# A graph layer on one core: how many edge groups fetch their node rows through TensorE, and who makes the one-hots

## The chip, the core and the metric

The kernel runs on one core of one Trainium2 chip. A core has TensorE (matrix products, PE in the profile), VectorE (DVE), ScalarE (ACT), GpSimd (POOL), SyncE (SP), which here only starts transfers, and 16 DMA engines. The metric is device microseconds for one execution; lower is better.

## The reference

One layer of a graph network over 6250 nodes and 200000 edges, 128 channels, fp32:

```python
h = relu(layernorm(x))
e = concat([h[src], edge_attr], axis=1) @ w1.T + b1          # 200000 x 128
e = elu(batchnorm(e))                                        # over all edges
agg = segment_sum(e, dst, 6250) / max(count(dst), 1)
out = elu(batchnorm(concat([h, agg], axis=1) @ w2.T + b2))
return x + out
```

The edges come sorted by `dst`; `src` is random.

## The kernel before

The product with `w1` is split: a table `p = h @ w1a.T` is made once for all nodes (49 tiles of 128) and written to memory (`p_dram`), and each edge adds the row `p[src]` to its own `edge_attr @ w1b.T`. Edges are handled in groups of 512 (128 partitions x 4); there are 391 groups, the last one short. The first loop, one step per group, is where the change lies. Three groups make a chunk, 130 chunks in all, for the loads of edges and the stores of results.

A step n of the first loop, on the engines:
- SP loads the edges of a chunk (L443), and stores the finished values `z` of a chunk to memory (L453), after the wait `z_complete`.
- TensorE transposes the edges of group n+1 (`turn_edges`, L793), does the one-hot pairs of the step (`pick_rows`, L832 and L833), counts edges per node (L841), multiplies the group's edges by the weights into a product bank (`product`, L801 and L805), and adds the four gathered blocks by transposes into the same bank (`add_gathered`, L820).
- ScalarE copies the transposed edges out of PSUM (`keep_eT`, L1002) and saves the result with the bias (`keep_z`, L1011).
- VectorE makes the one-hots of step n+1 (`match_nodes`, L1176), the counts and the batch statistics (L1166).
- GpSimd gathers: for a regular group four indirect DMAs (`gather`, L652), each fetching one row of `p` for 128 edges, into one of 12 slots. It may run between 9 and 12 regular groups ahead of TensorE.

Two ways relieve GpSimd of gathers. A *picked* group (33 of them, steps 25 to 377 by eleven) isn't gathered: its rows of `p` are made by TensorE as products of the table with one-hots. The table is held in SBUF as two parts, `p_high` and `p_low`, whose sum is exact; for each of the 49 table tiles VectorE compares the source numbers of the 512 edges (spread over the partitions in PSUM, `src_bank`) with the tile's node numbers, and TensorE accumulates two products (a *pair*) in the pick bank. The 49 one-hots of a picked group are spread over the steps before it by `blocks_of`, and pass through a ring of 8 lines. The sources come by `load_sources` (SP) and `spread_sources` (ScalarE, L1017). And for 15 *row groups* (`BY_ROWS`) one of the four columns is fetched row by row by SP (`fetch_rows`, L491): register loads of node numbers (L486), and 128 copies of 512 bytes, 16 in each chunk, in two halves, one before and one after the store of `z`.

PSUM has eight banks: two for transposed edges, two product banks (`z_bank`, used in turn), one pick bank, two for sources, one for counts. Steps 0 to 13 also split the table into its parts (`split_low` on VectorE, `split_high` on ScalarE, one piece of seven tiles every second step).

After the loop come a second loop over the edges (batch norm, elu, sums over windows of nodes; L687, L869, L1044, L1272, L880) and the node stage. The change doesn't touch them.

Of the kernel before, what the change touches and what calls it, by code (L numbers as in the profile page):

```python
# [47 lines left out]
ACT_TILES = 3  # L48
GAP = 11
RING = 8  # L50
HIGH_BITS = -4096
EDGE_BANKS = 2
# [18 lines left out]
def gnn_kernel(nc, x, src, dst, edge_attr, w1, b1, bn1_w, bn1_b, w2, b2, bn2_w, bn2_b, out):  # L71
# [18 lines left out]
    TAIL_E = TAIL_ROWS * K  # L90
    SPLIT_STEPS = 2 * LTURNS
    PICKED = range(SPLIT_STEPS + GAP, LOOPED, GAP)
# [11 lines left out]
    def regular_to(n):  # L104

        return n - picked_to(n)

    REGULAR_GROUPS = [n for n in range(GROUPS) if n not in PICKED]
# [38 lines left out]
    with ExitStack() as ctx:  # L147
# [151 lines left out]
        src_ready = sem("src_ready")  # L299
        node_hot_ready = sem("node_hot_ready")  # L300
        abs_out = sem("abs_out")
# [114 lines left out]
        def _(sp):  # L416
# [45 lines left out]
            def load_sources(j):  # L462

                n = PICKED[j]
                wait(sp, src_ready, j)
                sp.dma_start(src_all, src[n * GE:(n + 1) * GE].partition_broadcast(P)).then_inc(src_row_in, 16)

            row_src = src[0:FULL * GE].rearrange("(g p k) -> g k p", p=P, k=K)

            def load_row_indices(f):  # L470

                sp.dma_start(row_idx[:, f % 2, :], row_src[BY_ROWS[f]:BY_ROWS[f] + 1, ROW_K, :],
                             allow_slow_non_contiguous=True).then_inc(row_idx_in[f % 2], 16)

            def fetch_rows(c, half):
# [5 lines left out]
                if first == 0:  # L481
                    sp.wait_ge(p_out, 16 * LTURNS)
                    sp.wait_ge(row_idx_in[f % 2], 16 * (f // 2 + 1))
                    if f >= 2:
                        sp.wait_ge(q_ready, BY_ROWS[f - 2] + 1)
                _, nodes = nc.values_load_multi_w_load_instructions(  # L486
                    row_idx[0:1, f % 2, first:first + ROW_BATCH], engines=(mybir.EngineType.SP,), min_val=0, max_val=N - 1,
                    skip_runtime_bounds_check_because="node numbers are below N")
                for i, node in enumerate(nodes):
                    p = first + i  # L490
                    sp.dma_start(win_rows[p:p + 1, f % 2, :], p_dram[ds(node, 1), :]).then_inc(rows_in[f % 2], 16)  # L491
                if part == ROW_CHUNKS - 1 and half == 1 and f + 2 < len(BY_ROWS):
                    load_row_indices(f + 2)
# [241 lines left out]
        def _(pe):  # L735
# [61 lines left out]
            def product(n):  # L797
                edges = K * rows_of(n)
                pe.wait_ge(eT_ready, n + 1)
                if n in PICKED:  # L800
                    pe.matmul(pick_bank[:, 0:edges], wT[:, 1, :], t_buf[:, n % NPS, 0:edges], start=False, stop=True).then_inc(q_ready, 1)  # L801
                else:
                    r = regular_to(n)
                    wait(pe, q_saved, r - 1)
                    pe.matmul(z_bank[r % 2][:, 0:edges], wT[:, 1, :], t_buf[:, n % NPS, 0:edges], start=True, stop=False)  # L805

            def add_gathered(n):

                r = regular_to(n)
                rows = rows_of(n)  # L810
                missing = sum(1 for g in BY_ROWS if g <= n and regular_to(g) % U == r % U)
                pe.wait_ge(g_in[r % U], 16 * (K * (r // U + 1) - missing))
                if n in BY_ROWS:
                    f = BY_ROWS.index(n)
                    pe.wait_ge(rows_in[f % 2], 16 * P * (f // 2 + 1))
                for k in range(K):
                    gathered = g_buf[0:rows, r % U, k * C:(k + 1) * C]
                    if n in BY_ROWS and k == ROW_K:
                        gathered = win_rows[0:rows, f % 2, :]
                    last = pe.matmul(z_bank[r % 2][:, k * rows:(k + 1) * rows], gathered, ident[0:rows, 0:rows],  # L820
                                     start=False, stop=(k == K - 1), is_transpose=True)
                last.then_inc(q_ready, 1)

            def pick_rows(order, j, a):

                if a == 0:
                    wait(pe, picked_saved, j)
                pe.wait_ge(node_hot_ready, order + 1)
                if order == 0:
                    pe.wait_ge(low_ready, LTURNS)  # L830
                    pe.wait_ge(high_ready, LTURNS)
                pe.matmul(pick_bank, p_high[:, a, :], node_hot[order % RING], start=(a == 0), stop=False)  # L832
                last = pe.matmul(pick_bank, p_low[:, a, :], node_hot[order % RING], start=False, stop=False)  # L833
                last.then_inc(node_hot_used, 1)
# [126 lines left out]
        def _(act):  # L961
# [42 lines left out]
            def keep_z(n):  # L1004
# [4 lines left out]
                wait(act, z_counted, n - EB + 1)  # L1009
                bank, saved = (pick_bank, picked_saved) if n in PICKED else (z_bank[regular_to(n) % 2], q_saved)  # L1010
                act.activation(z_buf[:, n % EB, 0:edges], bank[:, 0:edges], ACT.Identity, bias=vecs[:, 5:6]).then_inc(saved, 1)  # L1011

            def spread_sources(j):

                act.wait_ge(src_row_in, 16 * (j + 1))
                wait(act, node_hot_ready, (j - 1) * NT)
                act.activation(src_bank[j % 2].rearrange("p (k g) -> p k g", k=K), src_all.rearrange("p (g k) -> p k g", k=K), ACT.Copy).then_inc(src_ready, 1)  # L1017

# [84 lines left out]
        def _(dve):  # L1103
# [64 lines left out]
            def match_nodes(order, j, a):  # L1168

                if a == 0:  # L1170
                    dve.wait_ge(src_ready, j + 1)
# [3 lines left out]
                wait(dve, node_hot_used, order - RING + 1)  # L1175
                dve.tensor_scalar(node_hot[order % RING], src_bank[j % 2], node_id[:, a:a + 1], None, ALU.is_equal).then_inc(node_hot_ready, 1)  # L1176

# [49 lines left out]
            for n in range(GROUPS + 1):  # L1227
# [6 lines left out]
                if n > 0:  # L1234
                    statistics(n - 1)
                if n < SPLIT_STEPS and n % 2 == 0:
                    split_low(n // 2)
                if n == LOOPED:
# [205 lines left out]
```

## Time and profile before

| | us |
|---|---|
| median of 3 runs | 2342.85 (2340.69 to 2343.63) |
| profiled execution, own time | 2348.8 |
| its span, first to last instruction | 2347.0 |

| engine | busy us | share |
|---|---|---|
| TensorE matmul | 2083.0 | 89% |
| TensorE weight load | 1501.4 | 64% |
| VectorE | 1962.6 | 84% |
| ScalarE | 814.7 | 35% |
| GpSimd | 1622.6 | 69% |

The first loop ends at about 1829 us of the span. The profile is one execution; durations and starts in it are of that execution, and the median of the timed runs stands a little beside it. Busy time is what the profile counts as work; register, semaphore and DMA-issuing instructions are not in it. Matmuls are pipelined, so the durations of matmuls overlap: how long a piece of TensorE's work takes is read from the distance between starts. The idle time that stands behind a group is that of its engine right before it, with what ended it; "issue" means that nothing the profile shows was waited for.

### The profile page before, as it was taken

What the parts mean: (1) busy time and instruction counts of PE and PEld (TensorE: products, weight loads), DVE (VectorE), ACT (ScalarE), POOL (GpSimd) and SP (SyncE); (2) the same over time, 40 slices, a digit from 0 to 9 for tenths busy, and PEclk for the clock granted to TensorE, in tenths of its full rate; (3) what the DMA queues carried; (4) which work ended last, traced back from release to release, by engine and by line L of the source; (5) the groups of instructions that cost most, each with busy time, mean ns of one, the idle gap of its engine ahead of it and who ended that gap; (6) DMA issues with size and microseconds to landing.
All of it is one profiled execution on the core that took longest, in us unless ns stands there. A gap on an engine that the chain in (4) does not pass through costs nothing.

```text
span 2347.0 us, 50356 instructions
## 1 busy us (share of the span) xinstructions
PE 2083.0 (89%) x13765; PEld 1501.4 (64%) x13765; DVE 1962.6 (84%) x3807; ACT 814.7 (35%) x1301; POOL 1622.6 (69%) x1673
## 2 busy tenths in 40 slices
PE   6599989899989899899898998999895799999996
PEld 5366666666666666666566666666663588888873
DVE  6489888889888889888898888888884688888886
ACT  5322222222222222223222222222222455555554
POOL 5777777777777777777777777777777455555543
PEclk8799999999999999999999999999997899999997
DMA  7545555555555555555555555555554777777641
GB/s 201 172 152 183 179 180 166 177 169 182 178 179 166 173 183 174 177 173 172 179 180 170 179 167 178 179 183 166 175 165 148 245 248 247 250 242 253 240 153 55
DMA packets 176479, 430.76 MB, mean 184 GB/s; under 512 B 36298, under 2 KB 64330, under 8 KB 176279
## 3 DMA queue, kind: packets, MB, share of 16 engines
q1 hardware_dynamic: 130648, 335.39, 41.5%
q0 software_dynamic: 45344, 92.86, 14.9%
q8 instruction: 76, 1.25, 0.2%
q14 instruction: 123, 1.01, 0.1%
q10 hardware_dynamic: 288, 0.26, 0.0%
HBM read 318.71 MB, written 109.66 MB: 183 GB/s over the span
## 4 chain that ended last, share of the span: by engine, by line
POOL 53%; PE 20%; issue 18%; DMA 4%; DVE 2%; DVEq 1%; ACT 1%; POOLq 0%; SPq 0%; ACTq 0%
POOL edge_buf L652 52%; PE ps L869 7%; PE ps L880 6%; DMA edge_buf<-p_table,src_idx 3%; PE ps L890 2%; POOL edge_buf L687 1%; PE ps L832 1%; PE ps L833 1%; DVEq L1283 1%; PE ps L820 1%; PE ps L805 1%; PE ps L944 1%; PE ps L945 0%; PE ps L793 0%; DVE edge_buf L1107 0%
## 5 line engine op out<-in xcount | busy, mean ns | idle before, releaser
L652 POOL DMA_INDIRECT edge_buf<-p_table,src_idx x1417 | 1351.7, 954 | 442.2 <-issue 427.0
L1011 ACT ACTIVATE edge_buf<-ps,vecs 128x512 f32<-128x512 f32 x391 | 269.1, 688 | 1277.2 <-PE ps L820 1236.2
L1176 DVE TENSOR_SCALAR node_hot_c<-ps,node_id 128x512 fp32r<-128x512 f32 x606 | 424.4, 742 | 28.0 <-PE ps L833 27.4
L1176 DVE TENSOR_SCALAR node_hot_a<-ps,node_id 128x512 fp32r<-128x512 f32 x607 | 424.9, 742 | 18.8 <-PE ps L833 12.1
L820 PEld LDWEIGHTS ps<-ident,edge_buf 128*128 128x128 f32 x1417 | 169.9, 144 | 420.3 <-DMA edge_buf<-p_table,src_idx 320.7
L805 PE MATMUL ps<-edge_buf,wT 128*128 128x512 f32 x716 | 404.7, 648 | 0.0
L820 PE MATMUL ps<-ident,edge_buf 128*128 128x128 f32 x1417 | 228.2, 285 | 181.9 <-DMA edge_buf<-p_table,src_idx 181.5
L687 POOL TENSOR_SCALAR edge_buf<-edge_buf,bn_k 128x1024 f32<-128x1024 f32 x196 | 234.5, 1197 | 210.5 <-PE ps L869 194.2
L1166 DVE BATCH_NORM_STATS2 stats<-edge_buf 128x6 f32<-128x512 f32 x384 | 262.8, 685 | 122.7 <-ACT edge_buf L1011 122.7
L1176 DVE TENSOR_SCALAR node_hot_b<-ps,node_id 128x512 fp32r<-128x512 f32 x404 | 287.3, 742 | 20.2 <-PE ps L833 20.0
L1044 ACT ACTIVATE edge_buf<-ps,minus_one 128x1024 f32<-128x1024 f32 x196 | 218.1, 1113 | 196.3 <-PE ps L869 196.3
L832 PE MATMUL ps<-node_hot_c,p_high 128*128 128x512 f32 x606 | 252.4, 416 | 4.1 <-ACT edge_buf L1011 4.1
L832 PE MATMUL ps<-node_hot_a,p_high 128*128 128x512 f32 x607 | 251.3, 414 | 3.5 <-ACT edge_buf L1011 3.4
L1272 DVE SCALAR_TENSOR_TENSOR edge_buf<-edge_buf,ps 128x1024 f32<-128x1024 f32 x196 | 237.7, 1213 | 17.3 <-issue 9.2
L793 PE MATMUL ps<-ident,edge_buf 128*128 128x128 f32 x1564 | 243.4, 280 | 0.6 <-DVE flag L1150 0.6
L833 PE MATMUL ps<-node_hot_c,p_low 128*128 128x512 f32 x606 | 241.1, 398 | 0.0
L833 PE MATMUL ps<-node_hot_a,p_low 128*128 128x512 f32 x607 | 240.0, 395 | 0.0
L1002 ACT ACTIVATE edge_buf<-ps 128x512 f32<-128x512 f32 x391 | 230.6, 590 | 4.5 <-PE ps L793 4.4
L869 PE MATMUL ps<-ident,edge_buf 128*128 128x128 f32 x1564 | 208.4, 277 | 13.7 <-POOL edge_buf L687 9.6
L880 PE MATMUL ps<-edge_buf,one_hot 128*64 128x128 f32 x3128 | 215.3, 280 | 0.4 <-ACT win_rows L1052 0.4
L793 PEld LDWEIGHTS ps<-ident,edge_buf 128*128 128x128 f32 x1564 | 192.1, 146 | 20.0 <-issue 19.0
L869 PEld LDWEIGHTS ps<-ident,edge_buf 128*128 128x128 f32 x1564 | 172.8, 142 | 28.2 <-POOL edge_buf L687 15.8
(118 smaller groups left out, 2379.7 us busy)
## 6 DMA issues: line engine op xcount, KB each, us to landing
edge_buf<-in_edge_attr SPq DMA_DIRECT2D x130, 768.0 KB
z_edges<-edge_buf SPq DMA_DIRECT2D x130, 768.0 KB
edge_buf<-z_edges SPq DMA_DIRECT2D x130, 768.0 KB, 4.3
win_rows<-p_table SPq DMA_DIRECT2D x1920, 0.5 KB
edge_buf<-p_table,src_idx POOLq DMA_INDIRECT x1417
w_all<-in_src SPq DMA_DIRECT2D x33, 256.0 KB
p_table<-x_sb SPq DMA_DIRECT2D x7, 448.0 KB, 2.8
agg<-inverse_counts SPq DMA_DIRECT2D x31, 101.0 KB, 5.0
```

The lines of the kernel that those rows point to most:

```text
L652: pool.indirect_dma_start(out=g_buf[0:rows, r % U, k * C:(k + 1) * C], out_offset=None, in_=p_dram[:, :], in_offset=bass.IndirectOffsetOnA ...
L687: pool.tensor_scalar(f_buf[:, f:f + 2, :].rearrange("p a b -> p (a b)")[:, 0:cols], zi_buf[:, 2 * q:2 * q + 2, :].rearrange("p a b -> p (a ...
L793: last = pe.transpose(edge_bank[n % EDGE_BANKS][:, k * rows:(k + 1) * rows], e_buf[0:rows, n % EB, k * C:(k + 1) * C], ident[0:rows, 0:rows])
L805: pe.matmul(z_bank[r % 2][:, 0:edges], wT[:, 1, :], t_buf[:, n % NPS, 0:edges], start=True, stop=False)
L820: last = pe.matmul(z_bank[r % 2][:, k * rows:(k + 1) * rows], gathered, ident[0:rows, 0:rows], start=False, stop=(k == K - 1), is_transpos ...
L832: pe.matmul(pick_bank, p_high[:, a, :], node_hot[order % RING], start=(a == 0), stop=False)
L833: last = pe.matmul(pick_bank, p_low[:, a, :], node_hot[order % RING], start=False, stop=False)
L869: last = pe.transpose(pair_bank[q % 2][0:rows, g, k * C:(k + 1) * C], f_buf[:, f + g, k * rows:(k + 1) * rows], ident[:, :])
L880: last = pe.matmul(ps[g * HALF:(g + 1) * HALF, 4, 0:C], one_hot[0:rows, q % NPS, g, k, :], m_buf[0:rows, q % NPS * 2 + g, k * C:(k + 1) * ...
L1011: act.activation(z_buf[:, n % EB, 0:edges], bank[:, 0:edges], ACT.Identity, bias=vecs[:, 5:6]).then_inc(saved, 1)
L1166: dve.bn_stats(own, z_buf[:, n % EB, 0:K * rows_of(n)]).then_inc(z_counted, 1)
L1176: dve.tensor_scalar(node_hot[order % RING], src_bank[j % 2], node_id[:, a:a + 1], None, ALU.is_equal).then_inc(node_hot_ready, 1)
```

## The change

Picked groups come every nine steps instead of eleven, from step 16 to 376: 41 instead of 33, and their one-hots are spread over nine steps, the picked one among them. There are two pick banks and one product bank. Of the 49 one-hots of a picked group ScalarE makes 12 (a = 2, 6, ..., 46), as `relu(1 - abs(node - source))` in two activations from a 16-bit copy of the sources in SBUF, which it makes itself; VectorE makes the other 37. The table is split in steps 0 to 6. Row groups are 20 instead of 15: their 128 rows are fetched in 6 chunks (21 or 22 rows each) instead of 8, and the node numbers of a chunk are loaded into registers in one request, before the store.

```diff
-GAP = 11
+GAP = 9
+BY_ACT = range(2, 49, 4)
-    SPLIT_STEPS = 2 * LTURNS
+    SPLIT_STEPS = LTURNS
     PICKED = range(SPLIT_STEPS + GAP, LOOPED, GAP)
 def blocks_of(step):
-                if g - (GAP - 1) + a * (GAP - 1) // NT == step]
-    ROW_CHUNKS = 8
-    ROW_BATCH = P // (2 * ROW_CHUNKS)
+                if g - (GAP - 1) + a * GAP // NT == step]
+    ROW_CHUNKS = 6
+    ROW_FIRST = [P * part // ROW_CHUNKS for part in range(ROW_CHUNKS + 1)]
...
+        src_16 = [t_buf[:, NPS, b * (GE // 2):(b + 1) * (GE // 2)].bitcast(I16) for b in range(2)]
-        z_bank = [ps[:, 2 + 2 * b, :] for b in range(2)]
-        pick_bank = ps[:, 3, :]
+        z_bank = ps[:, 2, :]
+        pick_bank = [ps[:, 3 + b, :] for b in range(2)]
 def fetch_rows(c, half):
-                first = (part * 2 + half) * ROW_BATCH
+                first, end = ROW_FIRST[part:part + 2]
+                middle = (first + end) // 2
+                if half == 0:
...
+                    _, row_nodes[c] = nc.values_load_multi_w_load_instructions(
+                        row_idx[0:1, f % 2, first:end], engines=(mybir.EngineType.SP,), ...)
+                for p in range(first, middle) if half == 0 else range(middle, end):
+                    sp.dma_start(win_rows[p:p + 1, f % 2, :], p_dram[ds(row_nodes[c][p - first], 1), :]).then_inc(rows_in[f % 2], 16)
 def product(n):
-                    wait(pe, q_saved, r - 1)
+                    wait(pe, q_saved, r)
 def pick_rows(order, j, a):
                 if a == 0:
-                    wait(pe, picked_saved, j)
-                pe.wait_ge(node_hot_ready, order + 1)
+                    wait(pe, picked_saved, j - 1)
+                if a in BY_ACT:
+                    pe.wait_ge(node_hot_act, matched_by_act(order) + 1)
+                else:
+                    pe.wait_ge(node_hot_dve, matched_by_dve(order) + 1)
 def spread_sources(j):                                    # ScalarE
...
                 act.activation(src_bank[j % 2]..., rows, ACT.Copy).then_inc(src_ready, 1)
+                act.activation(src_16[j % 2]..., rows, ACT.Copy).then_inc(src_16_ready, 1)
+            def match_nodes(order, j, a):                 # ScalarE
+                if a not in BY_ACT:
+                    return
+                i = matched_by_act(order)
+                act.wait_ge(src_16_ready, j + 1)
+                if i == 0:
+                    act.wait_ge(abs_out, 16)
+                wait(act, node_hot_used, order - RING + 1)
+                line = node_hot[order % RING]
+                act.activation(line, src_16[j % 2], ACT.Abs, bias=node_id[:, a:a + 1], scale=-1.0).then_inc(node_far, 1)
+                act.wait_ge(node_far, i + 1)
+                act.activation(line, line, ACT.Relu, bias=1.0, scale=-1.0).then_inc(node_hot_act, 1)
             for n in range(GROUPS):                       # ScalarE's loop
                 if n + 1 < GROUPS:
                     keep_eT(n + 1)
+                for block_next in blocks_of(n + 1):
+                    match_nodes(*block_next)
                 keep_z(n)
-                if n < SPLIT_STEPS and n % 2 == 1:
-                    split_high(n // 2)
+                if n < SPLIT_STEPS:
+                    split_high(n)
 def match_nodes(order, j, a):                             # VectorE
+                if a in BY_ACT:
+                    return
```

## Rows read from the trace of the kernel before

**Rows 1.** The chain that ended last: shares of the span by engine, by line.
```profile
POOL 53%; PE 20%; issue 18%; DMA 4%; DVE 2%; DVEq 1%; ACT 1%; POOLq 0%; SPq 0%; ACTq 0%
POOL edge_buf L652 52%; PE ps L869 7%; PE ps L880 6%; DMA edge_buf<-p_table,src_idx 3%; PE ps L890 2%; POOL edge_buf L687 1%; PE ps L832 1%; PE ps L833 1%; DVEq L1283 1%; PE ps L820 1%; PE ps L805 1%; PE ps L944 1%; PE ps L945 0%; PE ps L793 0%; DVE edge_buf L1107 0%
```
**Rows 2.** Groups of instructions: count, busy us, mean ns, idle time before.
```profile
L652 POOL DMA_INDIRECT edge_buf<-p_table,src_idx x1417 | 1351.7, 954 | 442.2 <-issue 427.0
L1011 ACT ACTIVATE edge_buf<-ps,vecs 128x512 f32<-128x512 f32 x391 | 269.1, 688 | 1277.2 <-PE ps L820 1236.2
...
L1002 ACT ACTIVATE edge_buf<-ps 128x512 f32<-128x512 f32 x391 | 230.6, 590 | 4.5 <-PE ps L793 4.4
```
**Rows 3.** Stretch 160 to 1750: L652 alone, then L1176 (VectorE's one-hots).
```profile
160.00:1750.00 1590.00, 1203.83 (x1267) 0.99 0.54 175
...
160.00:1750.00 1590.00, 1065.57 (x1569) 0.99 0.54 175
```
**Rows 4.** The chain in time: start us, us, what.
```profile
39.55 1.24 POOL edge_buf L652
...
97.19 4.88 DMA edge_buf<-p_table,src_idx
...
1822.23 6.69 DMA edge_buf<-p_table,src_idx
```
**Rows 5.** Stretches: length, busy PE, PEld, DVE, ACT, POOL, granted clock, DMA.
```profile
80.00:110.00 30.00, 19.59 (x84) 12.20 (x84) 11.21 (x22) 10.87 (x16) 22.92 (x24) 0.66 0.46 146
...
500.00:1000.00 500.00, 454.00 (x2496) 317.10 (x2496) 439.40 (x825) 140.62 (x232) 378.61 (x399) 0.99 0.54 175
1000.00:1500.00 500.00, 453.20 (x2482) 315.47 (x2480) 440.24 (x825) 139.98 (x230) 378.58 (x399) 0.99 0.55 175
...
160.00:1750.00 1590.00, 1445.88 (x7940) 1010.38 (x7939) 1398.39 (x2625) 447.25 (x737) 1203.83 (x1267) 0.99 0.54 175
```
**Rows 6.** Waits: us in total, times, longest.
```profile
PE ps L820 <- DMA edge_buf<-p_table,src_idx: 181.5, 126, 5.6
...
PE ps L832 <- ACT edge_buf L1011: 10.2, 30, 0.3
```
**Rows 7.** TensorE in order of time, two steps: start us, us.
```profile
163.68 0.60 PE L820 MATMUL ps<-ident,edge_buf 128*128 128x128 f32 x4
164.12 0.60 PE L793 MATMUL ps<-ident,edge_buf 128*128 128x128 f32 x4
...
165.03 0.39 PE L832 MATMUL ps<-node_hot_a,p_high 128*128 128x512 f32 x1
...
166.43 0.39 PE L832 MATMUL ps<-node_hot_b,p_high 128*128 128x512 f32 x1
...
168.39 0.60 PE L793 MATMUL ps<-ident,edge_buf 128*128 128x128 f32 x4
...
1762.69 0.60 PE L793 MATMUL ps<-ident,edge_buf 128*128 128x128 f32 x4
...
1765.21 0.60 PE L793 MATMUL ps<-ident,edge_buf 128*128 128x128 f32 x4
```
**Rows 8.** ScalarE's groups by form: busy us, mean ns, idle.
```profile
L1017 ACT ACTIVATE ps<-w_all 128x512 f32<-128x512 int32 x33 | 35.8, 1086 | 0.0
...
L1092 ACT ACTIVATE edge_buf<-hT,bn_k 128x512 f32 x8 | 6.4, 798 | 0.0
...
L975 ACT ACT_TABLE_LOAD x1 | 1.3, 1283 | 1.7 <-PEq L1433 1.7
```
**Rows 9.** DMA issues.
```profile
win_rows<-p_table SPq DMA_DIRECT2D x1920, 0.5 KB
```
**Rows 10.** SP's queue in order of time, one chunk.
```profile
902.81 0.41 SPq L443 DMA_DIRECT2D edge_buf<-in_edge_attr  x1
904.14 3.14 SPq L491 DMA_DIRECT2D win_rows<-p_table  x8
913.49 0.37 SPq L453 DMA_DIRECT2D z_edges<-edge_buf  x1
915.16 3.19 SPq L491 DMA_DIRECT2D win_rows<-p_table  x8
```
**Rows 11.** SP: the register loads of L486, and its wait before storing.
```profile
L486 SPq TENSOR_LOAD <-row_idx x240: 687/822/1206, 60.1 to 1683.1; - x120
...
SPq L453 <- ACT edge_buf L1011: 483.6, 115, 15.6
```

More of the change, by code:

```diff
@@ L106, in regular_to, with matched_by_act, matched_by_dve @@
         return n - picked_to(n)
+    def matched_by_act(order):
+        j, a = divmod(order, NT)
+        return j * len(BY_ACT) + sum(1 for b in BY_ACT if b < a)
+    def matched_by_dve(order):
+        return order - matched_by_act(order)
     REGULAR_GROUPS = [n for n in range(GROUPS) if n not in PICKED]
@@ L299, in gnn_kernel @@
         src_ready = sem("src_ready")
-        node_hot_ready = sem("node_hot_ready")
+        src_16_ready = sem("src_16_ready")
+        node_hot_dve = sem("node_hot_dve")
+        node_hot_act = sem("node_hot_act")
+        node_far = sem("node_far")
         abs_out = sem("abs_out")
@@ L465, in load_sources @@
                 wait(sp, src_ready, j)
+                wait(sp, src_16_ready, j)
                 sp.dma_start(src_all, src[n * GE:(n + 1) * GE].partition_broadcast(P)).then_inc(src_row_in, 16)
@@ L473, in load_row_indices @@
                              allow_slow_non_contiguous=True).then_inc(row_idx_in[f % 2], 16)
+            row_nodes = {}
             def fetch_rows(c, half):
@@ L479, in fetch_rows @@
                     return
-                first = (part * 2 + half) * ROW_BATCH
[L481 to L491, printed above, removed]
+                first, end = ROW_FIRST[part:part + 2]
+                middle = (first + end) // 2
+                if half == 0:
+                    if part == 0:
+                        sp.wait_ge(p_out, 16 * LTURNS)
+                        sp.wait_ge(row_idx_in[f % 2], 16 * (f // 2 + 1))
+                        if f >= 2:
+                            sp.wait_ge(q_ready, BY_ROWS[f - 2] + 1)
+                    _, row_nodes[c] = nc.values_load_multi_w_load_instructions(
+                        row_idx[0:1, f % 2, first:end], engines=(mybir.EngineType.SP,), min_val=0, max_val=N - 1,
+                        skip_runtime_bounds_check_because="node numbers are below N")
+                for p in range(first, middle) if half == 0 else range(middle, end):
+                    sp.dma_start(win_rows[p:p + 1, f % 2, :], p_dram[ds(row_nodes[c][p - first], 1), :]).then_inc(rows_in[f % 2], 16)
                 if part == ROW_CHUNKS - 1 and half == 1 and f + 2 < len(BY_ROWS):
@@ L819, in add_gathered @@
                         gathered = win_rows[0:rows, f % 2, :]
-                    last = pe.matmul(z_bank[r % 2][:, k * rows:(k + 1) * rows], gathered, ident[0:rows, 0:rows],
+                    last = pe.matmul(z_bank[:, k * rows:(k + 1) * rows], gathered, ident[0:rows, 0:rows],
                                      start=False, stop=(k == K - 1), is_transpose=True)
@@ L831, in pick_rows @@
                     pe.wait_ge(high_ready, LTURNS)
-                pe.matmul(pick_bank, p_high[:, a, :], node_hot[order % RING], start=(a == 0), stop=False)
-                last = pe.matmul(pick_bank, p_low[:, a, :], node_hot[order % RING], start=False, stop=False)
+                pe.matmul(pick_bank[j % 2], p_high[:, a, :], node_hot[order % RING], start=(a == 0), stop=False)
+                last = pe.matmul(pick_bank[j % 2], p_low[:, a, :], node_hot[order % RING], start=False, stop=False)
                 last.then_inc(node_hot_used, 1)
@@ L1009, in keep_z @@
                 wait(act, z_counted, n - EB + 1)
-                bank, saved = (pick_bank, picked_saved) if n in PICKED else (z_bank[regular_to(n) % 2], q_saved)
+                bank, saved = (pick_bank[PICKED.index(n) % 2], picked_saved) if n in PICKED else (z_bank, q_saved)
                 act.activation(z_buf[:, n % EB, 0:edges], bank[:, 0:edges], ACT.Identity, bias=vecs[:, 5:6]).then_inc(saved, 1)
@@ L1015, in spread_sources @@
                 act.wait_ge(src_row_in, 16 * (j + 1))
-                wait(act, node_hot_ready, (j - 1) * NT)
-                act.activation(src_bank[j % 2].rearrange("p (k g) -> p k g", k=K), src_all.rearrange("p (g k) -> p k g", k=K), ACT.Copy).then_inc(src_ready, 1)
+                wait(act, node_hot_dve, matched_by_dve((j - 1) * NT))
+                wait(act, node_far, matched_by_act((j - 1) * NT))
+                rows = src_all.rearrange("p (g k) -> p k g", k=K)
+                act.activation(src_bank[j % 2].rearrange("p (k g) -> p k g", k=K), rows, ACT.Copy).then_inc(src_ready, 1)
+                act.activation(src_16[j % 2].rearrange("p (k g) -> p k g", k=K), rows, ACT.Copy).then_inc(src_16_ready, 1)
+            def match_nodes(order, j, a):
[10 more added lines that the diff above has]
+                act.activation(line, line, ACT.Relu, bias=1.0, scale=-1.0).then_inc(node_hot_act, 1)
             def split_high(i):
@@ L1235, in _ @@
                     statistics(n - 1)
-                if n < SPLIT_STEPS and n % 2 == 0:
-                    split_low(n // 2)
+                if n < SPLIT_STEPS:
+                    split_low(n)
                 if n == LOOPED:
```

6 lines of the change are left out of this document (3 added, 3 removed).

## The prediction, as it stood before the result

> **What bounds the kernel now.** Read the chain of waits first: 52% of the span lies on one line, the gather that GpSimd issues [rows 1], and 18% more is its "issue" time. The table of groups says why: 1417 gathers are busy 1351.7 us and the 442.2 us of idle time before them is "issue" for 427.0 [rows 2], so GpSimd waits for nobody. The stretch view gives the pitch: 1267 gathers in 1590 us [rows 3], 1.2549 us each, busy and gap together. They run from 39.55 to 1822.23 [rows 4] (1782.68 us over 1416 pitches, 1.259 each; the first are a little slower), and the last one's data is waited for over 6.69 us [rows 4]. So the first loop ends at 1829 us, and the rest (windows and node stage, some 518 us) isn't touched by the diff. In the same stretch TensorE is busy 1445.9 of 1590 us, VectorE 1398.4, ScalarE 447.3 [rows 5]. TensorE's idle time belongs to late gathers: 181.5 us against 10.2 us for the bank of the picked group [rows 6]. The kernel is bound by the number of gathers, with TensorE close behind; ScalarE is the engine with room.
>
> **Terms of the change.**
>
> 1. Gathers. Picked groups go from 33 to 41 (steps 16 to 376 by nine), so 350 groups are gathered instead of 358; 20 of them, not 15, get one of their four columns by row copies. Gathers: 4 x 350 - 20 = 1380, against 4 x 358 - 15 = 1417. 37 fewer x 1.2549 = **46.4 us** off GpSimd. Its last issue moves to about 1822.2 - 46.4 = 1775.8, and the last data to 1782.5.
>
> 2. TensorE. It gets 8 x 49 = 392 more one-hot pairs. Three pairs take 166.43 - 165.03 = 1.40 us, so 0.467 each [rows 7], and 183 us more work, in an engine that had about that much idle or waiting. A step of five pairs takes 168.39 - 164.12 = 4.27 us [rows 7]; without pairs, 4.27 - 5 x 0.467 = 1.935; the gathered transposes in it are 164.12 - 163.68 = 0.44 [rows 7]. Nine steps after the change: 8 x 1.935 + (1.935 - 0.44) + 49 x 0.467 = 39.86 us, 4.43 a step. GpSimd in nine steps: eight groups of four less half a gather (one row group in 18 steps) = 31.5 x 1.2549 = 39.5, 4.39 a step. So in the steps with picking TensorE is now slightly the slower, and falls behind by 0.04 x 360 = 14 us, some three groups; the 12 gather slots let GpSimd be at least nine ahead, so it isn't held up. In the first 16 steps (no picked group) and the last 14, GpSimd needs 5.02 us a step and TensorE waits for it or catches up: a late step without pairs is 1765.21 - 1762.69 = 2.52 us [rows 7].
> TensorE's own path: step 16 starts not before its gathers, 39.55 + 64 x 1.27 + 4.88 of landing = 126 [rows 4]; 126 + 360 x 4.43 + 14 x 2.52 = 1756 us. GpSimd's is 1782.5. So GpSimd still ends last, by 26 us. The point from which TensorE decides is a step of (1782.5 - 126 - 35) / 360 = **4.50 us**; the point at which nothing is won, (1829 - 161) / 360 = **4.63 us**. Each 0.1 us a step above 4.50 costs 36 us.
> The granted clock is 0.99 in the stretch [rows 5]; that is the 2.4 GHz level with short falls to 1.2 GHz, 1% of 4.43, 0.04 a step: 4.47, still under 4.50. The Trainium skill ("TensorE: Matmul & The Clock Gate", Part 1) says that idleness throttles and activity releases; by that rule the 0.99 would go up, since the waits for gathers shrink. I don't count it.
>
> 3. Double pick bank. It takes away the wait of the first pair for the saving of the picked group, 10.2 us in all [rows 6]. That was beside GpSimd's time and brings nothing by itself; in the sum of 4.43 it isn't contained either.
>
> 4. Single product bank. The product of step n+1 now waits for the saving of n. Saving takes 0.688 us [rows 2] and starts right after the transposes; between it and the next product TensorE has 0.36 us of edge transposes, 5.4 pairs (2.5 us) and the counts: about 3 us of cover. It costs nothing as long as ScalarE is there in time; in the last 14 steps without pairs about 0.3 us shows in each, 4 us in a path with 26 to spare.
>
> 5. ScalarE. One-hots: 41 x 12 = 492, each two dependent activations. From above for one: 798 ns, the form that reads SBUF with two per-partition operands; from below 590 ns, PSUM without a bias [rows 8, 2]; I take 0.70 for the first (one bias, 688 ns in PSUM [rows 2]) and 0.65 for the second, 0.05 for the semaphore between: 1.40 us, bounds 1.2 and 1.7. The copy of the sources into 16 bits is a second 1.086 us [rows 8] each nine steps. A step: 0.590 + 0.688 + 1.33 x 1.40 + 2.17 / 9 = 3.38 us (3.1 to 3.8) of 4.43. Order within a step, from the end of the gathered transposes at 0: saving until 0.8, edge copy until 1.4, one or two one-hots until 2.8 or 4.2; they are wanted from 4.9 on. In the step with two source copies the one-hots of the step after next are late by 2.2 us, but that step (a from 39 to 43) has only one, ready at 5.0 and wanted at its fourth pair, 6.5. No wait arises. If it did, it would stand in front of the saving and then of the product (item 4).
> The Trainium skill ("ScalarE: Activation LUTs", Rules for kernel authors) says to put relu and the like on VectorE rather than ScalarE. The row of VectorE's one-hot supports it per piece, 0.68 us [rows 3] against my 1.40. By the rule the edit is a loss of 0.7 us per one-hot, but on an engine with 72% idle time.
>
> 6. VectorE. One-hots 41 x 37 = 1517 instead of 1617, at 1065.57 / 1569 = 0.679 us [rows 3]: 68 us less. Per step in the picking region: (1398.4 - 1065.6) / 352 steps = 0.95 for the rest, + 4.11 x 0.679 = 3.74 us of 4.43. Not a bound. Without the ScalarE share it would be 5.44 x 0.679 + 0.95 = 4.64, just over the point of no gain: items 1 and 5 need each other.
>
> 7. SP's queue. 2560 row copies instead of 1920 [rows 9]; eight take 3.19 us with 7 pitches, 0.42 each [rows 10]. A chunk of three steps now has 21.3, not 16: 8.9 us, plus edges 0.41 and store 0.37 [rows 10], sources and indices 0.25 on the mean, plus the register loads. A load for eight rows is 822 ns [rows 11] and 915.16 - 913.86 = 1.30 with its surroundings [rows 10]. The change makes one request for 21 or 22 values: 1.3 us if one load does it, 3.9 if it is split by eights. Sum 11.2 to 13.8 us, of 3 x 4.43 = 13.3. Today SP waits 483.6 us for the savings [rows 11], so there is room for the lower value; I take 12. The loads move to the half before the store, where it stood idle (from 907.3 to 913.5 [rows 10]); after the store come 10.7 copies without a load, 4.4 us, as long as today's 1.30 + 3.19. Next edges are so issued 1 to 2 us late, as today, four steps (18 us) ahead of use. Cost zero; at the upper end 0.5 us a chunk over 120 chunks, 60 us, of which the lead of the edges takes about 18 and GpSimd's surplus over TensorE 26: 16 us.
>
> 8. Split in seven steps. The same seven pieces, one each step. In the steps 3 to 15 TensorE and VectorE wait for gathers anyway. Picking starts at step 8, not 15, partly at the 1.2 GHz level (granted clock 0.66 from 80 to 110 us [rows 5]), a few us in TensorE's path, which has 26.
>
> **Sum.** The profiled execution took 2348.8 us (span 2347.0, 1.8 around it); 2348.8 - 46.4 = 2302.4. The median of the runs is 5.95 lower: 2296.5. The two paths now lie 10 to 26 us apart, and early in the picking, where TensorE has no lead to lose, late landings hit both; I add 5. Forecast **2301 us**.
>
> **Rivals.**
> A. TensorE takes over. Steps of 4.50 to 4.62 instead of 4.43 to 4.47. For it: TensorE busy 1446 of 1590 already, and before the change a step that follows a wait is dearer. Against: undisturbed steps are all 4.27 for five pairs. At 4.56 the loop ends at 1803, 21 us later: 2317 to 2320. Sign: waits for gathers nearly vanish, GpSimd waits for TensorE.
> B. SP becomes the bound (item 7, loads split by eights): 16 us beyond the cover, up to 30 if the landing of the edges uses up part of the lead; 2315 to 2330. For it: the arithmetic of the upper bound; against: 483.6 us of waits.
> C. Slower. ScalarE is the bound, since the one-hot pair is dearer than any row bears out, and the saving of the only product bank stands behind it. It decides from 1.28 + 0.24 + 1.33 x = 4.50, x = 2.24 us; no gain at 2.34; at 2.6 the step is 4.98 and the loop ends at 126 + 1793 + 35 = 1954, so 2470; at 2.45 it is 4.78 and 2395. Against: 798 ns is the dearest single form of this size. What could do it is a table load before each function (1.283 us [rows 8]); today's Identity, Copy, Relu and Exp need one in the whole kernel [rows 8]. The skill ("ScalarE: Activation LUTs", Table sets) has relu and abs in every set, which agrees with that as far as Relu goes; Abs is in no row.
> D. The change does less than it says: GpSimd's pitch grows, as more row copies and ScalarE's traffic slow it. 0.034 us a gather would eat all; the pitch is 500 / 399 = 1.253 in two stretches alike [rows 5]. It gives 2335 to 2345.
>
> **How the numbers follow.** Forecast 0.56 (its own range 2293 to 2309), A 0.20, B 0.09, C 0.08, D and unforeseen ties 0.07 (of which about half under no gain). What a measurement of this kernel can tell from no change is 0.2%, 4.7 us. Faster: 0.56 + 0.20 + 0.09 + 0.02 = 0.87; same 0.04; slower 0.09. Range: floor 2290 (46.4 plus a few us of better clock), up to 2328, which takes in A and most of B and leaves out C and D, 0.15.
>
> **What would show it.** GpSimd: x1380, pitch 1.25, no waits for TensorE over a few us, last issue at about 1776. TensorE: waits for gathers in the picking steps far below 181.5 us, five-pair steps still 4.27, no wait of the product for ScalarE. ScalarE: two forms of 0.6 to 0.75 us, x492 each, one table load. SP: waits for the savings down from 483.6 to 150 to 300 us, no wait of the edge transposes for edges. Wrong if GpSimd waits for TensorE by tens of us (A), if edges come late (B), if pairs wait for ScalarE (C).

## The result, and the profile after

The changed kernel takes **2438.33 us** (median of 4 runs, 2434.47 to 2441.4) against 2342.89: a ratio of 1.0404, 95% interval 1.0391 to 1.0417. It is 95 us slower, where 42 us faster was forecast. The profiled execution has a span of 2434.8 us.

The chain that ended last has changed its owner. It was GpSimd's gather and its issue time [rows 1]; now (shares of the span by engine, then by line):

```profile
PE 43%; SPq 36%; issue 10%; DMA 5%; POOL 2%; DVE 2%; ACT 1%; DVEq 0%; POOLq 0%; ACTq 0%
SPq L508 22%; SPq L504 11%; PE ps L900 8%; PE ps L889 7%; PE ps L852 7%; PE ps L853 7%; PE ps L822 4%; DMA edge_buf<-in_edge_attr 4%; PE ps L810 3%; POOL edge_buf L669 2%; PE ps L837 2%; PE ps L910 2%; SPq L456 1%; SPq L466 1%; PE ps L818 1%
```

L508 is SP's row copies, L504 its register loads, and what they delay is the load of edges. 36% of the span hangs on a queue that computes nothing. The waits say the same from the other side (us in total, times, longest; L810 are the edge transposes, L837 the gathered ones):

```profile
POOL edge_buf L669 <- PE ps L837: 146.0, 47, 8.5
...
PE ps L810 <- DMA edge_buf<-in_edge_attr: 99.2, 49, 4.6
ACT edge_buf L1031 <- DMA z_edges<-edge_buf: 96.9, 28, 6.5
...
PE ps L837 <- DMA edge_buf<-p_table,src_idx: 9.6, 6, 2.7
...
PE ps L822 <- ACT edge_buf L1031: 5.4, 9, 2.2
```

TensorE's waits for gathers shrank from 181.5 us [rows 6] to 9.6, as forecast. In their place TensorE waits for edges (99.2), ScalarE waits until a chunk of results has been stored (96.9), and GpSimd, which waited for nobody, waits for TensorE (146.0). The product's wait for the single bank is 5.4 us. The stretch of [rows 5], with the same columns, has less of everything but ScalarE and TensorE, and the clock is lower:

```profile
160.00:1750.00 1590.00, 1494.30 (x7992) 1081.34 (x7993) 1261.19 (x2328) 1003.37 (x1600) 1113.27 (x1176) 0.97 0.50 164
```

1176 gathers instead of 1267 were issued in it. SP's queue in order of time, to be read beside [rows 10] (start us, us, what):

```profile
905.23 0.41 SPq L456 DMA_DIRECT2D edge_buf<-in_edge_attr  x1
910.33 4.30 SPq L508 DMA_DIRECT2D win_rows<-p_table  x10
914.74 0.37 SPq L466 DMA_DIRECT2D z_edges<-edge_buf  x1
915.30 5.09 SPq L508 DMA_DIRECT2D win_rows<-p_table  x11
920.44 0.41 SPq L456 DMA_DIRECT2D edge_buf<-in_edge_attr  x1
925.72 4.38 SPq L508 DMA_DIRECT2D win_rows<-p_table  x11
930.20 0.36 SPq L480 DMA_DIRECT2D w_all<-in_src  x1
930.65 0.38 SPq L466 DMA_DIRECT2D z_edges<-edge_buf  x1
931.22 5.44 SPq L508 DMA_DIRECT2D win_rows<-p_table  x11
936.70 0.55 SPq L486 DMA_DIRECT2D row_idx<-in_src  x1
937.59 0.41 SPq L456 DMA_DIRECT2D edge_buf<-in_edge_attr  x1
939.91 3.99 SPq L508 DMA_DIRECT2D win_rows<-p_table  x10
```

In this stretch the queue has no idle place left. Between a load of edges and the first copy lies the register load: from 905.64 to 910.33 it is 4.69 us, from 920.85 to 925.72 4.87 us, but from 938.00 to 939.91 only 1.91 us. Read over the whole loop, the gap runs about 1.9, 4.7, 4.9, 1.8, 4.7, 4.9 through all 120 chunks. The six parts of a row group begin at rows 0, 21, 42, 64, 85 and 106: short gaps belong to 0 and 64. The load instruction itself (ns min/median/max), and SP's wait before storing, which was 483.6 us [rows 11]:

```profile
L504 SPq TENSOR_LOAD <-row_idx x120: 1587/4476/4699, 59.3 to 1799.2; - x120
...
SPq L466 <- ACT edge_buf L1031: 61.1, 11, 16.2
```

Before the change two loads of eight took about 0.72 us (after a load of edges) and 1.10 us (after a store); now one load of 21 values takes 4.48 us where the start is unlucky, and one of 22 takes 4.67. A chunk, measured over 100 of them, lasts (1653.07 - 190.26) / 100 = 14.63 us in the queue; it was 13.54.

### The profile page after: what moved, and what is told of

Its sections match the earlier page's. It is cut to its first block, busy times and chain, and to the rows that moved or that the text cites. A ratio compares the mean times of both kernels' runs of the same rounds, so it can differ in the third digit from the quotient of the medians.

```text
span 2434.8 us, 55129 instructions
## 1 busy us (share of the span) xinstructions
PE 2247.8 (92%) x14517; PEld 1665.1 (68%) x14517; DVE 1932.2 (79%) x3707; ACT 1477.2 (61%) x2334; POOL 1582.8 (65%) x1636
## 4 chain that ended last, share of the span: by engine, by line
PE 43%; SPq 36%; issue 10%; DMA 5%; POOL 2%; DVE 2%; ACT 1%; DVEq 0%; POOLq 0%; ACTq 0%
SPq L508 22%; SPq L504 11%; PE ps L900 8%; PE ps L889 7%; PE ps L852 7%; PE ps L853 7%; PE ps L822 4%; DMA edge_buf<-in_edge_attr 4%; PE ps L810 3%; POOL edge_buf L669 2%; PE ps L837 2%; PE ps L910 2%; SPq L456 1%; SPq L466 1%; PE ps L818 1%
## 5 line engine op out<-in xcount | busy, mean ns | idle before, releaser
L669 POOL DMA_INDIRECT edge_buf<-p_table,src_idx x1380 | 1309.8, 949 | 562.4 <-issue 406.2
L1217 DVE TENSOR_SCALAR node_hot_a<-ps,node_id 128x512 fp32r<-128x512 f32 x568 | 409.5, 746 | 121.6 <-PE ps L853 117.9
L1217 DVE TENSOR_SCALAR node_hot_c<-ps,node_id 128x512 fp32r<-128x512 f32 x567 | 409.0, 746 | 114.6 <-PE ps L853 112.4
L810 PE MATMUL ps<-ident,edge_buf 128*128 128x128 f32 x1564 | 245.7, 281 | 99.9 <-DMA edge_buf<-in_edge_attr 99.2
L852 PE MATMUL ps<-node_hot_a,p_high 128*128 128x512 f32 x754 | 319.2, 423 | 0.0
L852 PE MATMUL ps<-node_hot_c,p_high 128*128 128x512 f32 x753 | 317.6, 422 | 0.0
L837 PEld LDWEIGHTS ps<-ident,edge_buf 128*128 128x128 f32 x1380 | 174.1, 142 | 198.1 <-issue 181.8
L853 PE MATMUL ps<-node_hot_c,p_low 128*128 128x512 f32 x753 | 305.2, 405 | 0.0
L853 PE MATMUL ps<-node_hot_a,p_low 128*128 128x512 f32 x754 | 305.1, 405 | 0.0
L810 PEld LDWEIGHTS ps<-ident,edge_buf 128*128 128x128 f32 x1564 | 187.8, 145 | 133.6 <-DMA edge_buf<-in_edge_attr 114.5
L889 PE MATMUL ps<-ident,edge_buf 128*128 128x128 f32 x1564 | 209.4, 278 | 12.9 <-POOL edge_buf L704 6.6
L837 PE MATMUL ps<-ident,edge_buf 128*128 128x128 f32 x1380 | 210.0, 275 | 9.6 <-DMA edge_buf<-p_table,src_idx 9.6
L852 PE MATMUL ps<-node_hot_b,p_high 128*128 128x512 f32 x502 | 210.5, 419 | 0.0
```

The lines of the kernel that those rows point to most:

```text
L669: pool.indirect_dma_start(out=g_buf[0:rows, r % U, k * C:(k + 1) * C], out_offset=None, in_=p_dram[:, :], in_offset=bass.IndirectOffsetOnA ...
L810: last = pe.transpose(edge_bank[n % EDGE_BANKS][:, k * rows:(k + 1) * rows], e_buf[0:rows, n % EB, k * C:(k + 1) * C], ident[0:rows, 0:rows])
L837: last = pe.matmul(z_bank[:, k * rows:(k + 1) * rows], gathered, ident[0:rows, 0:rows], start=False, stop=(k == K - 1), is_transpose=True)
L852: pe.matmul(pick_bank[j % 2], p_high[:, a, :], node_hot[order % RING], start=(a == 0), stop=False)
L853: last = pe.matmul(pick_bank[j % 2], p_low[:, a, :], node_hot[order % RING], start=False, stop=False)
L889: last = pe.transpose(pair_bank[q % 2][0:rows, g, k * C:(k + 1) * C], f_buf[:, f + g, k * rows:(k + 1) * rows], ident[:, :])
```

## The experiments

Ten kernels ran. The kernel before, timed beside them, had medians of 2344.0 to 2344.7 us. Theory L: the start address of a register load decides what it costs, and by that SP's queue became the bound. The starts are counted in values of 4 bytes from the start of the row of indices. Rivals: the number of values in a load (N), the number of copies, or the new wait structure between TensorE and ScalarE.

**e1_aligned.** The changed kernel; only the starts of the parts move.

```diff
-    ROW_FIRST = [P * part // ROW_CHUNKS for part in range(ROW_CHUNKS + 1)]
+    ROW_FIRST = [0, 24, 40, 64, 88, 104, 128]
```

> Changed kernel with one edit: the six parts of a row group's 128 rows begin at rows 0, 24, 40, 64, 88, 104 instead of 0, 21, 42, 64, 85, 106, so that each register load starts at a multiple of eight values. Theory L (the load's start address decides: in the changed kernel the loads from rows 0 and 64 leave gaps of 1.9 us, those from 21, 42, 85, 106 gaps of 4.7 to 4.9): all loads take at most 1.8 us, SP's chunk falls from 14.63 us to about 12.6, SP waits again for the savings, and the kernel takes 2298 to 2320 us. Theory N (the number of values in one load decides): the four loads of 24 take 4.5 us and more, and the time stays at 2420 to 2450.

Measured: **2288.88 us**, ratio 0.9764 (0.9747 to 0.9782). The load, SP's wait before storing, and TensorE in the middle of the loop (busy PE, PEld, DVE, ACT, POOL, granted clock):

```profile
L504 SPq TENSOR_LOAD <-row_idx x120: 1157/1609/1741, 60.0 to 1639.6; - x120
...
SPq L466 <- ACT edge_buf L1031: 178.1, 91, 16.0
...
500.00:1500.00 1000.00, 1000.00 (x5526) 727.39 (x5526) 873.26 (x1610) 691.33 (x1106) 756.71 (x799) 1.00 0.54 180
...
PE ps L837 <- DMA edge_buf<-p_table,src_idx: 16.2, 11, 4.6
```

No load takes over 1.74 us, though four of six bring 24 values. SP has 178 us to wait again, and the kernel is 149 us faster than the changed one with the same instructions in number and kind: theory L holds, N falls. A chunk lasts (1508.82 - 180.73) / 100 = 13.28 us, 4.43 a step, the figure of item 2. TensorE is busy without a gap for 1000 us at a clock of 1.00. The queue's own work in a chunk was expected at 12.6 us; now it waits for the engines, and a chunk lasts as long as three steps of TensorE. The time lies below the expected range, 2298 to 2320, which went by a forecast that this kernel beats.

**e4_round_down.** More values, but an aligned start: the same copies, and each load begins at the multiple of eight below.

```diff
+                    start = first // 8 * 8
                     _, row_nodes[c] = nc.values_load_multi_w_load_instructions(
-                        row_idx[0:1, f % 2, first:end], ...)
+                        row_idx[0:1, f % 2, start:end], ...)
...
-  row_nodes[c][p - first]
+  row_nodes[c][p - first // 8 * 8]
```

> Changed kernel; the same 21 or 22 copies in the same chunks, but each load starts at the multiple of eight at or below the first row and so brings up to 26 values, the first of them unused. Theory L: loads of 26 take 2 us at most, SP's chunk about 12.7, 2298 to 2320 us. Theory N: more values, so loads of 4.5 to 5.5 us, 2440 to 2480 us.

Measured: 2292.4 us (0.9756 to 0.9793), again below the expected range. All 120 loads, then one of those that bring 26 values:

```profile
L505 SPq TENSOR_LOAD <-row_idx x120: 1588/1631/2065, 58.3 to 1641.9; - x120
...
L505 SPq TENSOR_LOAD <-row_idx x1: 2033/2033/2033, 314.5 to 314.5; - x1
```

The median, 1.63 us, is that of the loads of 21 and 24 values; the 26 values from row 16 take 2.03 us, where the 21 from row 21 took 4.48. More values in less than half the time, with the same copies: it is the start alone.

**e2_fetch_as_before.** The changed kernel with the row fetches of the kernel before: `ROW_CHUNKS = 8`, loads of eight values in each half, 15 row groups.

```diff
-    ROW_CHUNKS = 6
+    ROW_CHUNKS = 8
+    ROW_BATCH = P // (2 * ROW_CHUNKS)
...
+                first = (part * 2 + half) * ROW_BATCH
+                _, nodes = nc.values_load_multi_w_load_instructions(
+                    row_idx[0:1, f % 2, first:first + ROW_BATCH], ...)
...
```

> Changed kernel with the row fetches of the kernel before (8 chunks for a row group, 15 row groups, two loads of eight values), everything else of the change kept. If SP's row fetches are the whole loss, gathers are 1385, SP's chunk needs about 10 us, and the forecast's sum holds but for 5 gathers: 2303 to 2320 us. If TensorE's path (single product bank, ScalarE's one-hots) has a part in the loss, 2330 to 2400, with GpSimd waiting for TensorE by tens of us and no waits for edges.

Measured: 2297.62 us (0.978 to 0.9823), with SP waiting for the savings as long as it used to:

```profile
SPq L466 <- ACT edge_buf L1029: 486.2, 130, 15.6
```

Bank layout, ScalarE's one-hots, the split and the spacing of nine have no part in the loss. The time lies 5 us below the lower end of what was expected.

**e3_old_with_new_fetch.** The reverse: the kernel before with the changed row fetches only.

```diff
-    ROW_CHUNKS = 8
-    ROW_BATCH = P // (2 * ROW_CHUNKS)
+    ROW_CHUNKS = 6
+    ROW_FIRST = [P * part // ROW_CHUNKS for part in range(ROW_CHUNKS + 1)]
...
(fetch_rows as in the change)
```

> Kernel before with the row fetches of the changed one alone (6 chunks, 20 row groups, one load of 21 or 22 values in the first half); groups, banks, split and one-hots as before; 1412 gathers. If SP is the cause: chunk of SP 14.6 us against 13.5 that GpSimd sets, 120 of them, less the lead of the edges: 80 to 120 us slower, 2420 to 2460. If the new wait structure (TensorE, ScalarE) is the cause: 5 gathers fewer, 2335 to 2345.

Measured: 2428.43 us, ratio 1.0357 (1.0335 to 1.0379). Its load, and the wait of the edge transposes (busy us, mean ns, then idle before):

```profile
L490 SPq TENSOR_LOAD <-row_idx x120: 1587/4473/4697, 58.8 to 1790.3; - x120
...
L796 PE MATMUL ps<-ident,edge_buf 128*128 128x128 f32 x1564 | 254.4, 288 | 169.5 <-DMA edge_buf<-in_edge_attr 168.9 <-DVE flag L1153 0.6
```

The same load price, and TensorE waits 169 us for edges. The row fetches alone cost 84 us in a kernel whose other parts are as before. A chunk lasts 14.6 us here too: both kernels go at the pace of SP's queue, which is why they end within 10 us of each other.

**e10_old_aligned_twenty.** e3 with the six starts of e1; nothing else differs.

> Kernel before with the changed one's row fetches (6 chunks, 20 row groups, one load a chunk), but parts beginning at 0, 24, 40, 64, 88, 104. Only the starts of the loads differ from the kernel that took 2428.4 us. Theory: the whole loss goes, and 5 gathers fewer are left, 2335 to 2342 us. Rival (the number of copies has a part in the loss): 2345 to 2420.

Measured: 2338.74 us, ratio 0.9976 (0.9966 to 0.9987). SP waits again, and the last gather is issued at 1810.83 instead of 1822.23 [rows 4]:

```profile
SPq L453 <- ACT edge_buf L1014: 188.8, 73, 15.6
...
1810.83 0.90 POOL L655 DMA_INDIRECT edge_buf<-p_table,src_idx  x1 [0.30 <-issue]
```

With 20 row groups and aligned loads the kernel before gets 5.6 us from five gathers fewer. The 640 additional copies cost nothing by themselves.

**e5_multiples_of_4.** How coarse must the start be? Changed kernel with

```diff
+    ROW_FIRST = [0, 20, 44, 64, 84, 108, 128]
```

> Changed kernel with the parts of a row group's rows beginning at 0, 20, 44, 64, 84, 108: all multiples of four values (16 bytes), four of the six not multiples of eight. Seen so far: slow from 21, 42, 85, 106, fast from multiples of eight. If a start on 32 bytes is what counts, the loads from 20, 44, 84, 108 take 4.2 to 5.1 us and the kernel 2430 to 2450 us; if 16 bytes are enough, all take 1.2 to 1.8 us and the kernel 2285 to 2295.

Measured: 2293.59 us (0.9761 to 0.9794).

```profile
L504 SPq TENSOR_LOAD <-row_idx x120: 1357/1396/1659, 60.2 to 1641.7; - x120
```

Starts on 16 bytes are fast. 42 and 106, which are 8 bytes off such a start, and 21 and 85, 4 bytes off, were slow. So a start on a multiple of 16 bytes is enough, and one of 8 bytes isn't.

**e7_old_shifted.** The price of bad starts where SP has room: kernel before, batches at 0, 7, 15, 23, ...

```diff
-                first = (part * 2 + half) * ROW_BATCH
+                batch = part * 2 + half
+                first, end = batch * ROW_BATCH - (batch > 0), (batch + 1) * ROW_BATCH - (batch < 2 * ROW_CHUNKS - 1)
```

> Kernel before with one edit: the 16 batches of a row group begin at 0, 7, 15, 23, ... instead of 0, 8, 16, ..., so 15 of 16 loads of eight values start off the multiple of eight. Theory: a load off it takes 0.21 us per value, 1.6 to 1.9 us instead of 0.82, 240 x about 0.9 = 215 us more work in SP's queue, which waits 483.6 us for the savings: SP waits about 270 us, the time stays within 2340 to 2350. Rival (a slow load hurts by itself, wherever SP has room, by late copies or stores): 2360 or more.

Measured: 2345.19 us, ratio 1.0003 (0.9994 to 1.0013).

```profile
L487 SPq TENSOR_LOAD <-row_idx x240: 1099/2480/4039, 59.1 to 1682.1; - x120
...
SPq L453 <- ACT edge_buf L1012: 134.7, 54, 15.6
```

The time stays, SP's wait goes from 483.6 us [rows 11] to 134.7. The price was underrated: 349 us less waiting, not 215. The forecast of 1.6 to 1.9 us a load holds for the loads that follow a load of edges; those that follow a store are dearer, and already were before the change. One load of eight of each kind, in the kernel before (L486) and here (L487):

```profile
L486 SPq TENSOR_LOAD <-row_idx x1: 715/715/715, 402.9 to 402.9; - x1
L486 SPq TENSOR_LOAD <-row_idx x1: 1037/1037/1037, 396.6 to 396.6; - x1
...
L487 SPq TENSOR_LOAD <-row_idx x1: 1863/1863/1863, 403.3 to 403.3; - x1
L487 SPq TENSOR_LOAD <-row_idx x1: 3186/3186/3186, 409.8 to 409.8; - x1
```

Over all of them the medians are 0.72 and 1.10 us before, 1.86 and 3.31 here. Why a load is dearer behind a store is open. In the changed kernel no load stands there.

**e8_sixteen_shifted.** Slow loads in front of the store, but a smaller sum: changed kernel with 16 rows a chunk.

```diff
-    ROW_CHUNKS = 6
-    ROW_FIRST = [P * part // ROW_CHUNKS for part in range(ROW_CHUNKS + 1)]
+    ROW_CHUNKS = 8
+    ROW_FIRST = [0, 15, 31, 47, 63, 79, 95, 111, 128]
```

> Changed kernel with 8 chunks for a row group (15 row groups, 1385 gathers) and one load a chunk before the store, at 0, 15, 31, 47, ..., 111: slow loads as in the changed kernel, but 16 values and 16 copies. SP's chunk: 16 x 0.42 + 3.4 + 0.3 + 1.0 = 11.4 us, under TensorE's 13.3. Theory (only the sum of SP's work in a chunk decides): 2292 to 2305 us, as with the old fetches (2297.6). Rival (the slow load in front of the store delays the stores and so ScalarE and TensorE even below the sum): 2320 or more.

Measured: 2295.45 us (0.978 to 0.9813).

```profile
L504 SPq TENSOR_LOAD <-row_idx x120: 1548/3472/3690, 60.6 to 1641.9; - x120
...
SPq L466 <- ACT edge_buf L1031: 228.3, 125, 15.6
...
L504 SPq TENSOR_LOAD <-row_idx x1: 1571/1571/1571, 382.1 to 382.1; - x1
```

A load of 3.47 us in seven chunks of eight costs nothing, as the chunk's sum stays under 13.3 us. It is the sum that decides, not the place. Beside 4.48 for 21 values it also gives the price of a value at a bad start: (4.476 - 3.472) / 5 = 0.20 us. The last line is a load from row 0, of only 15 values: it takes 1.57 us, though 16 values from an aligned start take 1.16 in e1. An estimate that puts these loads in one row: each costs about 0.3 us and 0.2 us a step, where a step is four values from an aligned start on, and a single value at a bad start or where fewer than four are left. Sixteen aligned values are four steps (1.16 us), 20 are five (1.38), 24 are six (1.61), 15 are three and three, six (1.57), 26 are six and two, eight (2.03); 16 at a bad start are sixteen (3.47). No run was made for this rule; it is read from loads that happened to be there.

**e6_no_scalar_hots.** Does VectorE need ScalarE's help? e1 with

```diff
-BY_ACT = range(2, 49, 4)
+BY_ACT = ()
```

> Aligned version (parts at 0, 24, 40, 64, 88, 104) with no one-hots made by ScalarE: VectorE makes all 49. The prediction's item 6 makes a step 5.44 x 0.679 + 0.95 = 4.64 us on VectorE against 4.43 on TensorE: 360 x 0.21 = 76 us more than the aligned version's 2289, 2350 to 2370, TensorE waiting for one-hots. If instead the work of VectorE isn't a bound by itself, or ScalarE's one-hots cost as much as they take off, 2285 to 2310.

Measured: 2336.92 us, ratio 0.9967 (0.9957 to 0.9977); the same columns as above:

```profile
160.00:1700.00 1540.00, 1534.72 (x8268) 1081.63 (x8267) 1540.00 (x2853) 472.86 (x750) 1155.36 (x1214) 1.00 0.55 175
```

VectorE is busy all the time. ScalarE's twelve one-hots are worth 48 us here. The time lies between the two ranges that were expected, and the theory's 61 to 81 us was too much: it priced a one-hot by busy time over count (0.679 us), while one-hots that follow each other without a gap start every 0.66 us and overlap; the stretch has 338 steps of 4.56 us, not 4.64.

**e9_gap_ten.** Are TensorE and GpSimd level in e1? e1 with `GAP = 10`.

> Aligned version with a picked group every ten steps (37 of them, 1396 gathers, 196 pairs fewer). The trace of the aligned version has TensorE busy all the time, but its last gather is issued only at 1770.4 us. If the two paths are level, as the prediction's sum says, GpSimd takes over at once: 16 gathers x 1.2549 = 20 us, last issue at 1790, 2305 to 2312 us. If TensorE alone bounds the aligned version, 196 pairs x 0.467 = 92 us of its work are gone and the time falls below 2285.

Measured: 2316.38 us (0.9863 to 0.991).

```profile
1789.07 0.90 POOL L669 DMA_INDIRECT edge_buf<-p_table,src_idx  x1 [0.30 <-issue]
...
PE ps L837 <- DMA edge_buf<-p_table,src_idx: 93.4, 77, 3.6
```

GpSimd is the bound at once: the last gather comes at 1789 against 1770 in e1, as expected, and TensorE waits for gathers again (93.4 us against 16.2). In e1 TensorE was never idle over 1000 us, and GpSimd hardly waited for it:

```profile
POOL edge_buf L669 <- PE ps L837: 2.4, 8, 0.3
```

So in e1 the two are level. The time is 4 us above the expected range, and its step from e1, 27.5 us, some 9 us more than that of the last issue; see the last section.

## Why the prediction was wrong

**The step that failed is item 7, the price of a register load, and with it the sum of SP's queue.** It gave two values for the one load of a chunk, 1.3 us and 3.9 us, and took 12 us for the chunk, near the lower one. The lower value was read from a row in which every load starts on a multiple of eight values [rows 10, 11]. The diff showed starts of 21, 42, 85 and 106, and nothing in the prediction looked at them. Measured: gaps of (1.9 + 4.7 + 4.9) / 3 = 3.8 us on the mean, 2.5 us more than the lower value. The second term was off too: the copies of a batch follow each other at 0.46 us on the mean in the changed kernel, against 0.43 in the kernel before, while 0.42 was taken from one batch; that is 0.9 us a chunk, and why the pace differs is open. 21.3 x 0.46 + 3.8 + 0.41 + 0.37 + 0.25 = 14.6, measured 14.63. The mean gap stayed just inside the upper value for a load; what lies beyond the sum's upper end of 13.8 is the copies. They wouldn't have sufficed alone: in e1 they go at 0.46 as well, the mean gap is 1.7, and the sum of 12.5 stays under TensorE's 13.28.

Above 13.28 the queue is 1.35 us a chunk too long, 162 us over 120 chunks; the changed kernel lost 149 against e1. That leaves 13 us of cover, where item 7 counted 18 for the lead of the edges and 26 for GpSimd's surplus: the latter isn't there, since TensorE and GpSimd are level (e9).

**Rival B had the right queue, with another cause and a wrong size.** It named the queue, the sum and the sign to look for, a wait for edges. Its cause, loads split by eights, isn't what happened: each request was one instruction (x120), dear by its start. It gave 2315 to 2330 and a chance of 0.09, for 483.6 us of waits spoke against it. That total was the weak argument: spread over 120 chunks it is 4.0 us each. The change adds to each chunk 5.3 copies (2.4 us) and a load of 3.6 us on the mean where two of 0.72 and 1.10 stood (1.8 us), 4.2 us, and the slower pace of the other 16 copies (0.6 us). The row that mattered was the sum per chunk.

**Rivals A, C and D** didn't come. In e1 gathers still start every 1.255 us, so nothing slowed GpSimd (D), and ScalarE's two forms are as cheap as item 5 said (C, below). A's sign, waits for gathers nearly gone and GpSimd waiting for TensorE, does stand in the changed kernel, but behind the waits for edges; in e1 GpSimd's wait is 2.4 us.

**Item 1** held where SP is out of the way: e1 issues its last gather at 1770.40, forecast 1775.8; 1380 of them are counted, of 950 ns each.

**Item 2** held in its step: 4.43 us a step forecast, 13.28 / 3 = 4.43 measured in e1, and a five-pair step is still 912.53 - 908.26 = 4.27 us (e1, L810 in order of time):

```profile
903.52 0.60 PE L810 MATMUL ps<-ident,edge_buf 128*128 128x128 f32 x4
908.26 0.60 PE L810 MATMUL ps<-ident,edge_buf 128*128 128x128 f32 x4
912.53 0.60 PE L810 MATMUL ps<-ident,edge_buf 128*128 128x128 f32 x4
```

Its other figure, 26 us by which GpSimd would end after TensorE, was too high (e9).

The granted clock between 500 and 1500 us is 1.00 in e1, where TensorE never pauses, 0.99 before the change [rows 5], and 0.97 in the changed kernel, whose waits for edges last up to 4.6 us. The Trainium skill ("TensorE: Matmul & The Clock Gate", Part 1) says that TensorE is throttled by default and that activity releases the throttle. These three values agree with it, in both directions. How much of the changed kernel's loss is of this kind wasn't separated; the queue's own sum already gives its 14.6 us a chunk.

**Items 3 and 4** held: no wait of the pairs for the picked group's saving is left, and that for the single product bank is 5.4 us in all.

**Item 5** held. ScalarE's two forms, whose sum was forecast at 1.35 us without the semaphore (the lines of one ring buffer, 186 of the 492 of each form; the others are alike), and one table load in the kernel:

```profile
L1052 ACT ACTIVATE node_hot_c<-edge_buf,node_id 128x512 fp32r<-128x512 int16 x186 | 133.7, 719 | 10.5 <-PE ps L853 10.5
L1054 ACT ACTIVATE node_hot_c<-node_hot_c 128x512 fp32r<-128x512 f32 x186 | 117.5, 632 | 5.9
...
L995 ACT ACT_TABLE_LOAD x1 | 1.3, 1283 | 1.7 <-PEq L1474 1.7
```

Per piece ScalarE is the dearer engine: 1.35 us against 0.75 for VectorE's one instruction (e1). In time it pays all the same: e6 shows VectorE full and ScalarE not, and the dearer piece saved 48 us. The Trainium skill ("ScalarE: Activation LUTs", Rules for kernel authors) says to use VectorE and not ScalarE for relu and the like. The price of a piece agrees with that; the time of this kernel came out the other way, because VectorE was the fuller engine.

**Item 6** held in kind and was 0.08 us a step too high (e6). **Item 8** wasn't tested by itself; the fast kernels from e1 on contain the short split.

The sum, in which item 7 costs nothing, was 2301 us; it compares with 2288.9 in e1, and 2292.4, 2293.6, 2295.5 and 2297.6 in e4, e5, e8 and e2. Even with the queue out of the way the best of them lies 1 us under the floor of the range, 2290. Most of its 12 us under the sum are the 5 us added for landings, which weren't needed, and the 5.4 us by which the last gather came earlier than forecast. The version to keep is e1: it beats the kernel before by 2.4% and the changed one by 6.1%.

## What to carry to other kernels

A queue that only issues transfers has a sum of its own, per period of the loop, and must be added up like an engine's: every copy, every register load, every store; as long as it is under the period nothing shows (e7, e8), and above it nearly each microsecond counts (149 of 162 us here). When a tile of indices is cut into parts of another size, look at where each part starts: a start that wasn't a multiple of four 32-bit values made a register load of 21 values nearly three times as long (4.48 us against 1.6). A wait total of hundreds of microseconds on a queue should be divided by the number of periods before it is called room.

## What the runs showed of the hardware

- A load of several 32-bit values into SP's registers, where it follows a load of edges, costs 0.72 us for eight, 1.16 for sixteen, 1.6 for 21 to 24 and 2.03 for 26 when it starts on a multiple of 16 bytes of its row; elsewhere 1.86 for eight, 3.47 for sixteen and 4.48 for 21, 0.20 us a value. Starts 4, 8 and 12 bytes off were slow, starts on 16 and 32 bytes fast. That values are fetched four at a time where they can be, and otherwise one by one, would fit these figures and the 1.57 us for 15 values from row 0, but wasn't tested.
- A load of eight behind a store on the same queue costs 1.10 us aligned and 3.31 off. Open why.
- The granted clock over 1000 us was 1.00, the 2.4 GHz level, for a TensorE that is busy throughout.
- Open: the part of the kernel after the first loop, the same code in all, took between 508.7 us (e1) and 520.0 us (e6) from GpSimd's first instruction after the statistics to the end, 515.4 in the kernel before and 519.2 in e9. That is 7 of the 55 us that e1 gains, and why e9 lies above its expectation.
